# A prefetch hint for the closing branch of every engine's loop, in a cross-attention and mixture-of-experts kernel

## The chip, the cores and the metric

The kernel runs on one core of one Trainium2 chip. The time is the device time of one execution in microseconds (us); the number for a kernel is the median of its runs. Besides, one execution was profiled, and all rows of the profile come from that one.

The engines are TensorE (PE, with its weight loads as PEld), VectorE (DVE), ScalarE (ACT), GpSimd (POOL) and SyncE (SP). A "q" behind the name (PEldq, SPq) marks an instruction of that engine's sequencer: a wait, a branch, the issue of a DMA.

## What is computed

The reference is one layer of cross-attention and one layer of top-1 routed experts, each on a layer norm and each added to its input. Cut to its core:

```python
# x: (128, 128, 256), ctx: (128, 128, 192), 16 heads of 16
def xattn(x, context, Wq, Wk, Wv, Wo):
    q, k, v = heads(x @ Wq), heads(context @ Wk), heads(context @ Wv)
    attn = softmax(einsum('bhid,bhjd->bhij', q, k) * 0.25)      # the mask is all ones
    return merge(einsum('bhij,bhjd->bhid', attn, v)) @ Wo

def ffn(x, Wg, bg, W1, b1, W2, b2):                              # 16 experts, 1024 slots each
    score = softmax(xf @ Wg + bg); gate, idx = max(score), argmax(score)
    pos = place of the token within its expert; keep = pos < 1024
    h = relu(buf @ W1 + b1); y = h @ W2 + b2                     # per expert, 256 -> 1024 -> 256
    return where(keep, y[idx, pos] * gate, 0)

x = x + xattn(layernorm(x), ctx, ...)
x = x + ffn(layernorm(x), ...)
```

## The kernel before

The program has two phases, `attention_phase` and `expert_phase`. In each, every engine has its own instruction stream, written as a function of a step; the engines meet only at semaphores.

**The attention phase** works on groups of four sequences (512 tokens), 32 groups. A step number `c` runs from -3 to 32, and the work of one group is spread over several steps. In step `c` the engines prepare group `c + 2` (transposes, queries and keys, their split into three bf16 parts), take the row maxima of group `c + 1`, and do scores, softmax and the output of group `c`. The three parts of queries and keys go to DRAM and come back stacked over the partitions, as `Qs` and `Ks`, so that one matmul of 97 or 99 rows gives a score of full precision.

What is in a step, in the order of the queues:

- SyncE (lines 319 to 377): waits for `parts_stored` (the parts of group `c + 1` are in DRAM) and for `s2_done` (all scores by key of the step before); issues six DMAs into `Qs` (L329), three into `Ks` (L332) and the mask row (L336). Then it waits for `mparts_ready` and issues the two rows of negated maxima `Mparts` of group `c` into `Qs` (L342). Then come the load of `xr`, the store of finished rows, the stores of the parts of group `c + 2` (L362) and the next inputs (L369).
- TensorE (`step` of its block): first `between_scores` (rest of the group before, values, transposes, the transpose of the maxima for `Mparts`, three of the four queries-and-keys products), then the interleaved `scores_by_key` (L995), `scores_by_query` (L1012) and `weigh_values` (L1026). The first `scores_by_key` waits for `mrows_loaded`, so for the landing of `Mparts`.
- The maxima come from VectorE (L625), the exponentials from ScalarE (L539), the low part from GpSimd (L422).

The helper `steps` (L126) writes the code of each engine: the steps -3 to 0 in line, then a loop of 13 iterations with two steps each (an odd one, then an even one: 1 and 2, up to 25 and 26), then the steps 27 to 32 in line. The loop's closing branch, L131 in the profile, so lies between an even step and the next odd one. Each engine has its own loop and its own branch; nothing synchronises them there.

**The expert phase** runs over 32 halves of an expert (512 slots each), two matmul layers per half with weights and activations split into high and low parts. Its helper `halves` (L1142) writes the halves -1 to 3 in line, then a loop of 6 iterations with four halves each (L1148), then the last four in line.

In both helpers the loop is made by `eng.Fori(0, times)`: a register counts up, and a compare-and-branch at the end goes back to the loop's first instruction.

Of the kernel before, what the change touches and what calls it, by code (L numbers as in the profile page):

```python
# [51 lines left out]
NH = 2 * E  # L52
# [73 lines left out]
def steps(eng, do, chain=None, first=-3, loop=(1, 13), last=NG):  # L126

    start, times = loop
    for c in range(first, start):
        do(Step(c))  # L130
    with eng.Fori(0, times) as j:  # L131
        if chain:
            chain.enter(j)
        do(Step(start, j))
        do(Step(start + 1, j))
        if chain:
            chain.leave(times)
    for c in range(start + 2 * times, last + 1):
        do(Step(c))


def attention_phase(nc, io, dr, sem, both):

    with ExitStack() as ctx:
# [147 lines left out]
        def _(sp):  # L292
# [26 lines left out]
            def step(st):  # L319
# [52 lines left out]
                if st.c == NG - 2 and st.j is None:  # L372
# [4 lines left out]
                    load_weights(nc, io, both, sp, slice(0, 1))  # L377

            steps(sp, step)
            for p in range(2):  # L380
                wait_apart(sp, x1_stored[p], 16 * NG // 2)
# [7 lines left out]
        def _(pool):  # L389
# [20 lines left out]
            def step(st):  # L410
# [31 lines left out]
                if st.has(-1):  # L442
# [3 lines left out]
                    for b in range(G):  # L446
# [3 lines left out]
                        ).then_inc(dispatched[p], 16)  # L450

            steps(pool, step, chain)

        @block.scalar
        def _(act):
# [35 lines left out]
            def step(st):  # L491
# [25 lines left out]
                for t in range(G + 1):  # L517
                    for k in range(4):
# [25 lines left out]
                        if t == 3 and k == 0 and st.has(-1):  # L544
                            act.wait_ge(oh_ready, st.n(1, 0))
                            nc.scalar.activation(expl[:], lg[:], ACT.Exp).then_inc(expl_done, 1)

            steps(act, step)

        @block.vector  # L550
# [527 lines left out]
def expert_phase(nc, io, dr, sem, both):  # L1078
    with ExitStack() as ctx:  # L1079
# [64 lines left out]
        def halves(eng, do, first=-1):  # L1144

            for c in range(first, 4):
                do(Half(c))
            with eng.Fori(0, NH // 4 - 2) as j:  # L1148
                for c in range(4):
                    do(Half(4 + c, j))  # L1150
            for c in range(NH - 4, NH):
                do(Half(c))
# [3 lines left out]
        @block.sync  # L1156
        def _(sp):
            def load_expert(st, d):
                q = st.expar(d)
                e = bass.ds(st.expert(1, d), 1)  # L1160
                load_weights(nc, io, both, sp, e)
                sp.dma_start(b2[q][:], io["L0_ffn_b2"][e].broadcast_to([P, D])).then_inc(b2_loaded[q], 16)

            sp.dma_start(rows[0][:], rows_in[0]).then_inc(rows_loaded[0], 16)
            sp.dma_start(b2[0][:], io["L0_ffn_b2"][0:1].broadcast_to([P, D])).then_inc(b2_loaded[0], 16)
            sp.dma_start(rows[1][:], rows_in[1]).then_inc(rows_loaded[1], 16)
            wait_apart(sp, w_ready, 1)
            load_expert(Half(2), 0)

            def do(st):  # L1170
                if st.has(2, NH):
                    p = st.par(2)
                    wait_apart(sp, out_ready, st.n(1, 0, 1))
                    q = bass.ds(st.n(1, 2), 1)
                    sp.dma_start(rows[p][:].rearrange("p (q s) n -> p q s n", q=1),
                                 rows_in[q].rearrange("q p s n -> p q s n")).then_inc(rows_loaded[p], 16)
                if st.c % 2 == 1 and st.has(3, NH):
                    wait_apart(sp, w_ready, st.expert(1, 3))
                    load_expert(st, 3)

            halves(sp, do, first=0)
            for p in range(2):
                wait_apart(sp, scattered[p], 16 * NS * NH // 2)

        @block.gpsimd
        def _(pool):
            def do(st):
                if st.has(0, NH):
                    p = st.par(0)
                    wait_apart(pool, out_ready, st.n(1, 0, 1))  # L1190
                    for s in range(NS):
                        nc.gpsimd.indirect_dma_start(  # L1192
                            out=out2d, out_offset=bass.IndirectOffsetOnAxis(ap=ids[p][:, s:s + 1], axis=0),
                            in_=yo[p][:, s, :], in_offset=None, bounds_check=NT - 1, oob_is_err=False,
                        ).then_inc(scattered[p], 16)

            halves(pool, do)

        @block.scalar
        def _(act):  # L1200
# [33 lines left out]
            def do(st):  # L1234
# [5 lines left out]
                if st.c % 2 == 0 and st.has(2, NH):  # L1240
                    high_of_weights(st, 2)

            halves(act, do)

        @block.vector
# [158 lines left out]
```

## Time and profile before

| | us |
|---|---|
| median of 3 runs | 2447.78 |
| lowest and highest | 2447.22, 2449.06 |
| profiled execution, first to last instruction (span) | 2436.5 |
| median of the runs less the span | 11.3 |
| TensorE matmuls busy in the span | 1978.5 (81%) |
| VectorE, ScalarE, GpSimd busy | 1407.7, 1155.1, 649.8 |

The span is the profiled execution's own time; what lies around it (start and end of a program) is in the runs' times and not in the span. A busy share is an average over the two phases, which have different limits, so rows of single stretches are used below. A matmul's record is as long as its way through the engine, so records overlap; gaps are what tells. The granted clock (PEclk) is TensorE's clock as a share of 2.4 GHz; it has two levels here, 1.0 (2.4 GHz) and 0.5 (1.2 GHz), and a value between is a mean over a stretch.

### The profile page before, as it was taken

How to read it: one execution, taken by the hardware profiler on the slowest of the kernel's cores; microseconds unless marked ns; L12 is line 12 of the kernel's file. 1: busy time of each engine (PE TensorE's matmuls, PEld its weight loads, DVE VectorE, ACT ScalarE, POOL GpSimd, SP SyncE). 2: the span in 40 equal slices, each digit the busy share in tenths (PEclk: the TensorE clock that was granted, in tenths of full speed). 3: DMA queues.
4: the chain of work that ended last, by engine and by line, in shares of the span. 5: the costliest groups of instructions: out<-in, count | busy, mean ns of one | idle time of the engine just before them, and what ended most of it. 6: DMA issues, size and time to landing. Idle time of an engine off the chain costs nothing. (4 is left out here: it accounts for less than half of the span.)

```text
span 2436.5 us, 50244 instructions
## 1 busy us (share of the span) xinstructions
PE 1978.5 (81%) x17795; PEld 1664.9 (68%) x17795; DVE 1407.7 (58%) x3499; ACT 1155.1 (47%) x2049; POOL 649.8 (27%) x676
## 2 busy tenths in 40 slices
PE   3577867867878678678786888586999999999998
PEld 3456656655666566566665666465899898998997
DVE  6356655655666466566664666454656655655663
ACT  2244434544544355345443454343655546555553
POOL 3023322423333233333432333110221111112122
PEclk8588878988889789798897888786999999999999
DMA  9987866777667767776786667622222223223220
GB/s 245 230 178 153 151 144 153 155 147 142 158 147 146 152 157 151 144 152 156 151 153 142 155 149 126 132 81 69 90 95 101 89 72 121 86 67 122 71 90 32
DMA packets 203689, 320.11 MB, mean 131 GB/s; under 512 B 16966, under 2 KB 185535, under 8 KB 197392
## 3 DMA queue, kind: packets, MB, share of 16 engines
q1 hardware_dynamic: 191248, 286.32, 51.3%
q0 software_dynamic: 12288, 31.48, 5.6%
q8 instruction: 130, 2.13, 0.4%
q14 instruction: 23, 0.19, 0.0%
HBM read 201.04 MB, written 118.00 MB: 131 GB/s over the span
## 5 line engine op out<-in xcount | busy, mean ns | idle before, releaser
L625 DVE TENSOR_REDUCE M<-psS 128x4 f32<-128x512 f32 x512 | 350.4, 687 | 414.7 <-PE psS L1012 401.0
L539 ACT ACTIVATE PT<-psS,group_scale 128x512 f32<-128x512 f32 x512 | 344.1, 696 | 393.8 <-PE psS L995 390.7
L995 PE MATMUL psS<-Qs,Ks 99*128 99x128 bf16 x2048 | 220.9, 236 | 286.1 <-DMA Qs<-Mparts 279.1
L995 PEld LDWEIGHTS psS<-Qs,Ks 99*128 99x128 bf16 x2048 | 154.1, 106 | 331.0 <-issue 224.0
L422 POOL TENSOR_TENSOR parts<-deep,parts 128x512 bf16<-128x512 f32 x128 | 148.5, 1161 | 640.2 <-ACT parts L468 640.2
L1192 POOL DMA_INDIRECT out_dram<-yo,ids x128 | 134.4, 1050 | 634.3 <-DVE yo L1310 603.6
L1227 ACT ACTIVATE hf<-psH,bias 128x512 f32<-128x512 f32 x256 | 176.6, 690 | 263.6 <-PE psH L93 227.8
L91 PE MATMUL psY<-w_high,h_high 128*128 128x256 f32 x1024 | 288.7, 282 | 0.0
L92 PE MATMUL psY<-w_high,h_low 128*128 128x256 f32 x1024 | 286.4, 280 | 0.0
L93 PE MATMUL psY<-w_low,h_high 128*128 128x256 f32 x1024 | 285.9, 279 | 0.0
L1252 DVE TENSOR_TENSOR h_low<-hf,h_high 128x512 fp32r<-128x512 f32 x256 | 177.3, 692 | 149.1 <-ACT h_high L1230 149.1
L1012 PE MATMUL psS<-Ks,Qs 97*128 97x128 bf16 x2048 | 223.5, 237 | 19.3 <-DMA Ks<-maskrow_dram 16.7
L1026 PE MATMUL psAV<-PT,V 128*32 128x128 f32 x4096 | 212.2, 286 | 0.4 <-ACT OT L530 0.4
L91 PE MATMUL psH<-xeT_high,w_high 128*128 128x512 f32 x512 | 202.6, 396 | 1.4 <-DVE xeT_low L1252 1.4
L93 PE MATMUL psH<-xeT_low,w_high 128*128 128x512 f32 x512 | 202.3, 395 | 0.0
L92 PE MATMUL psH<-xeT_high,w_low 128*128 128x512 f32 x512 | 202.2, 395 | 0.0
L91 PEld LDWEIGHTS psY<-w_high,h_high 128*128 128x128 f32 x1024 | 192.4, 188 | 1.5
L92 PEld LDWEIGHTS psY<-w_high,h_low 128*128 128x128 f32 x1024 | 192.2, 188 | 1.5
L93 PEld LDWEIGHTS psY<-w_low,h_high 128*128 128x128 f32 x1024 | 191.8, 187 | 0.0
L1012 PEld LDWEIGHTS psS<-Ks,Qs 97*128 97x128 bf16 x2048 | 148.7, 107 | 52.2 <-issue 25.3
L447 POOL DMA_INDIRECT rows_dram<-xr,sloti x128 | 129.6, 1012 | 182.4 <-issue 109.8
L1230 ACT ACTIVATE h_high<-psH,bias 128x512 fp32r<-128x512 f32 x256 | 174.4, 681 | 0.0
(187 smaller groups left out, 4283.6 us busy)
## 6 DMA issues: line engine op xcount, KB each, us to landing
Qs<-qparts_dram SPq DMA_DIRECT2D x192, 256.0 KB, 9.5
qparts_dram<-parts SPq DMA_DIRECT2D x64, 384.0 KB, 5.4
kparts_dram<-parts SPq DMA_DIRECT2D x64, 384.0 KB, 2.8
Ks<-kparts_dram SPq DMA_DIRECT2D x32, 768.0 KB, 19.0
rows_dram<-empty_row SPq DMA_DIRECT2D x16, 1040.0 KB, 16.8
rows<-rows_dram SPq DMA_DIRECT2D x32, 520.0 KB, 3.7
wide<-in_x SPq DMA_DIRECT2D x32, 512.0 KB, 4.2
Ks<-kparts_dram SPq DMA_DIRECT2D x32, 512.0 KB, 20.6
```

The lines of the kernel that those rows point to most:

```text
L91: nc.tensor.matmul(out, a[0], b[0], start=first, stop=False)
L92: nc.tensor.matmul(out, a[1], b[0], start=False, stop=False)
L93: return nc.tensor.matmul(out, a[0], b[1], start=False, stop=last)
L422: nc.gpsimd.tensor_tensor(part[:, c, 2, :], rest[i], part[:, c, 1, :], ALU.subtract).then_inc(low_ready, 1)
L539: nc.scalar.activation(PT[t % 2][:, 4 * k:4 * k + 4, :], psS2[k % 2][:], ACT.Exp, scale=group_scale[st.par(0)][:, t:t + 1]).then_inc(exp_d ...
L625: nc.vector.tensor_reduce(M[:, t, 4 * k:4 * k + 4], psS1[k % 2][:], AX_X, ALU.max).then_inc(max_done, 1)
L995: last = nc.tensor.matmul(psS2[k % 2][:, i, :], Ks[p][0:r, h, t * S:(t + 1) * S], Qs[p][0:r, h, t * S:(t + 1) * S], start=True, stop=True)
L1012: last = nc.tensor.matmul(psS1[k % 2][:, i, :], Qs[p][0:r, h, t * S:(t + 1) * S], Ks[p][0:r, h, t * S:(t + 1) * S], start=True, stop=True)
L1026: last = nc.tensor.matmul(psAV[32 * i:32 * i + 32, k, :], V[st.par(0)][:, t - 1, h * VW:h * VW + 32], PT[(t - 1) % 2][:, h, :], start=True ...
L1227: nc.scalar.activation(hf[m % 2][:], psH[m % 4][:], ACT.Relu, bias=bias[p][:, m:m + 1]).then_inc(hf_kept, 1)
L1230: nc.scalar.activation(h[0][:, m, :], psH[m % 4][:], ACT.Relu, bias=bias[p][:, m:m + 1]).then_inc(h_high_ready, 1)
L1252: return nc.vector.tensor_tensor(part, whole, high.bitcast(F32), ALU.subtract)
```

## The change

Both loops are built by the library's own function with `hint_back_edge=True`. [...] The closing branch stays, and so do the number of iterations and all else in the loops. In the attention phase this is 13 hints per engine, in the expert phase 6.

```diff
@@ -128,7 +128,7 @@
     start, times = loop
     for c in range(first, start):
         do(Step(c))
-    with eng.Fori(0, times) as j:
+    with eng.bass.Fori(0, times, engines=(eng.engine,), hint_back_edge=True) as j:
         if chain:
             chain.enter(j)
         do(Step(start, j))
@@ -1145,7 +1145,7 @@
 
             for c in range(first, 4):
                 do(Half(c))
-            with eng.Fori(0, NH // 4 - 2) as j:
+            with eng.bass.Fori(0, NH // 4 - 2, engines=(eng.engine,), hint_back_edge=True) as j:
                 for c in range(4):
                     do(Half(4 + c, j))
             for c in range(NH - 4, NH):
```

## Rows read from the trace of the kernel before

**Rows 1.** The page, part 2: TensorE's busy tenths and granted clock, 40 slices.

```profile
PE   3577867867878678678786888586999999999998
PEclk8588878988889789798897888786999999999999
```

**Rows 2.** Line 131: count, duration ns min/median/max, first and last start us.

```profile
L131 PEldq COMPARE_BRANCH  x13: 83/8899/11033, 240.7 to 1411.7; - x13
L131 DVEq COMPARE_BRANCH  x13: 50/56/67, 242.5 to 1413.4; - x13
```

**Rows 3.** Line 131 on TensorE's queue, 430 to 1300 us, then 337 to 338.

```profile
L131 PEldq COMPARE_BRANCH  x9: 8609/8930/11033, 437.0 to 1215.6; - x9
...
L131 PEldq COMPARE_BRANCH  x1: 236/236/236, 337.7 to 337.7; - x1
```

**Rows 4.** Timeline of TensorE, stalled back edge: start us, us, operation [idle before].

```profile
533.47 0.43 PE L1026 MATMUL psAV<-PT,V 128*32 128x128 f32 x8
541.46 0.69 PE L861 MATMUL psO<-ident,On 128*128 128x128 f32 x2 [7.56 <-issue]
```

**Rows 5.** DMA queues, 532.4 to 541.4 us: packets, MB, share of engines.

```profile
q8 instruction: 2, 0.03, 2.5%
```

**Rows 6.** Line 1148 (expert loop) on TensorE's queue, columns as in rows 2.

```profile
L1148 PEldq COMPARE_BRANCH  x6: 76/210/242, 1865.1 to 2332.8; - x6
```

**Rows 7.** Windows, expert loop: length, busy us (count) by engine, PEclk, DMA, GB/s.

```profile
1865.00:2333.00 468.00, 468.00 (x3044) 423.48 (x3044) 280.57 (x521) 262.14 (x400) 82.25 (x80) 1.00 0.28 91
```

**Rows 8.** Waits of TensorE over the span: us in total, times, longest us.

```profile
PE psS L995 <- DMA Qs<-Mparts: 279.1, 30, 16.6
PE psO L861 <- issue: 77.6, 10, 9.9
```

**Rows 9.** Timeline of SyncE's queue, an unstalled step, then a stalled one.

```profile
336.25 2.66 SPq L329 DMA_DIRECT2D Qs<-qparts_dram  x6
...
344.58 1.15 SPq L342 DMA_DIRECT2D Qs<-Mparts  x2
...
435.57 2.65 SPq L329 DMA_DIRECT2D Qs<-qparts_dram  x6
...
454.18 1.86 SPq L342 DMA_DIRECT2D Qs<-Mparts  x2
```

**Rows 10.** Timeline of TensorE: first scores, stalled step, then an even one.

```profile
461.58 0.39 PE L995 MATMUL psS<-Qs,Ks 99*128 99x128 bf16 x4 [0.50 <-DMA Qs<-Mparts]
...
508.26 0.60 PE L995 MATMUL psS<-Qs,Ks 99*128 99x128 bf16 x4 [11.62 <-DMA Qs<-Mparts]
...
514.72 0.39 PE L995 MATMUL psS<-Qs,Ks 99*128 99x128 bf16 x4
```

**Rows 11.** Windows, stack issue to first scores: ten stalled, three unstalled steps.

```profile
sum 267.90, PE 171.48 PEld 144.54 DVE 126.97 ACT 83.17 POOL 62.16; mean PE 17.15 PEld 14.45 DVE 12.70 ACT 8.32 POOL 6.22
...
sum 79.80, PE 44.68 PEld 37.01 DVE 38.21 ACT 24.23 POOL 19.77; mean PE 14.89 PEld 12.34 DVE 12.74 ACT 8.07 POOL 6.59
```

**Rows 12.** Windows, first scores to next stack issue: same steps.

```profile
658.80:678.90 20.10, 19.97 (x280) 15.31 (x280) 16.20 (x46) 14.70 (x27) 9.64 (x9) 1.00 0.54 179
755.80:777.30 21.50, 21.11 (x280) 16.52 (x280) 16.37 (x46) 14.76 (x27) 9.63 (x9) 0.92 0.50 167
sum 207.20, PE 205.15 PEld 158.16 DVE 164.15 ACT 147.62 POOL 99.97; mean PE 20.52 PEld 15.82 DVE 16.41 ACT 14.76 POOL 10.00
...
362.80:386.10 23.30, 23.25 (x280) 18.59 (x280) 16.51 (x46) 14.79 (x27) 9.56 (x9) 0.83 0.46 152
sum 68.50, PE 67.66 PEld 53.68 DVE 49.48 ACT 44.29 POOL 28.75; mean PE 22.55 PEld 17.89 DVE 16.49 ACT 14.76 POOL 9.58
```

**Rows 13.** Windows, whole steps: ten stalled, four odd unstalled, twelve even.

```profile
sum 475.10, PE 376.64 PEld 302.70 DVE 291.11 ACT 230.78 POOL 162.14; mean PE 37.66 PEld 30.27 DVE 29.11 ACT 23.08 POOL 16.21
...
sum 198.00, PE 149.13 PEld 120.32 DVE 115.28 ACT 91.33 POOL 58.61; mean PE 37.28 PEld 30.08 DVE 28.82 ACT 22.83 POOL 14.65
...
sum 596.60, PE 449.45 PEld 363.85 DVE 350.29 ACT 273.74 POOL 193.96; mean PE 37.45 PEld 30.32 DVE 29.19 ACT 22.81 POOL 16.16
```

## The prediction

> **What bounds the kernel now.** I read the page's engine shares first. In the 40 slices TensorE's busy share falls in two halves: the attention phase up to about 1660 us, where TensorE has gaps and its granted clock goes up and down, and the expert phase after it, where both are near full [rows 1]. So there are two questions: what a loop's closing branch costs in each phase, and whether that cost lies on the path.
>
> The branch has a record of its own. In the loop of `steps` it runs 13 times on each engine. On VectorE it takes 50 to 67 ns; on TensorE the median is 8,899 ns, the longest 11,033, the shortest 83 [rows 2]. In order of time, the 12 taken TensorE branches are ten of 8.6 to 11.0 us (at 240.7 us, and the nine from 437.0 to 1215.6) and two of 236 ns (at 337.7 and 1312.9; one of them is shown); the last, not taken, is the 83 ns one [rows 3]. The work queued before the branch still runs, then TensorE stands still for 7.56 us, put down to "issue", so to no semaphore; two packets of the instruction queue fall in that stall [rows 4, 5]. So ten back edges stall on code that is not there; this is what a prefetch hint can take away. VectorE, ScalarE, GpSimd and SyncE have nothing to gain in either loop. In the expert loop TensorE's branch takes 76 to 242 ns, and between 1865 and 2333 us TensorE is busy for 468.00 of 468.00 us: nothing to gain there either [rows 6, 7].
>
> What sets the time of an attention step: SyncE issues the stack loads (`Qs`, `Ks`) of the next group, then the two `Mparts` rows of this group; TensorE does `between_scores` and must then wait for `Mparts` before the first `scores_by_key`. That wait is TensorE's largest, 279.1 us in 30 waits [rows 8]. The last scores release the next step's stack loads (`s2_done`), and the circle closes. So a step is two stretches: from the stack loads' issue to the first scores, and from the first scores to the next issue.
>
> **The first stretch does not shrink when the stall goes.** In a stalled step the stack loads start at 435.57 and `Mparts` is issued at 454.18, 18.6 us later, because the stall delays the maxima; the scores start at 461.58, 26.0 us after the loads [rows 9, 10]. In the unstalled odd step the loads start at 336.25, `Mparts` goes out at 344.58, only 8.3 us later, and the scores start at 362.8, 26.6 us after [rows 9]. Issued 10 us earlier, it arrives no earlier, for it is queued behind megabytes of stack. Over all ten stalled steps the first stretch sums to 267.9 us, 26.8 each; over three unstalled steps with the same place in the pair (the loop's two, and the first after it) 79.8 us, 26.6 each [rows 11]. So of 8.9 us of stall at most 0.2 us per step shows. The cover is TensorE's wait for `Mparts`: 11.62 us in a step without a stall, 0.50 us in a stalled one [rows 10]. If the DMA had been 9 us faster, the stall would be on the path.
>
> **The second stretch grows when the stall goes.** In the ten stalled steps it sums to 207.2 us, 20.7 each; in the three unstalled ones to 68.5 us, 22.8 each [rows 12]. The matmuls are the same, 280 of each kind. What differs is the granted clock: 1.00 in a typical stalled step, 0.83 in the unstalled one. The order of idleness explains it. Without the stall TensorE finishes `between_scores` early and then waits 11.62 us at one stretch; the clock falls to 1.2 GHz and the first scores run at it: the group of four matmuls takes 0.60 us at 508.26 and 0.39 us again at 514.72 [rows 10]. With the stall the long idle lies ahead of `between_scores`, the slow clock is spent on that work, under the cover of the DMA, and the scores start at 2.4 GHz. The whole steps say the same: ten stalled ones sum to 475.1 us (47.51 each), the four unstalled odd ones to 198.0 us (49.50 each), the twelve even steps, which have no branch ahead of them, to 596.6 us (49.72 each) [rows 13].
>
> **The sum.** (a) Ten stalls go on TensorE, ten times about 8.7 us. On the path this is worth the first stretch's difference, 26.8 less 26.6, so 0.2 us each: 2 us gained. (b) Ten scoring stretches go from 20.7 to 22.8 us: 2.1 us each, 21 us lost. Both together I take from the whole steps: 10 x (49.50 - 47.51) = 19.9 us lost. The bounds: with the even steps' 49.72 it is 22.1 us; with the pairs, where an even step behind an unstalled one took 49.5 and 49.6 us and not 49.72, some 2 us less, so 18. (c) The hint itself is one more instruction at the top of each of 13 + 6 iterations on five engines. No row shows one; the nearest is VectorE's branch, 50 to 67 ns [rows 2], so 19 x 0.06 = 1.2 us per engine if it were all exposed, and nothing where the engine waits afterwards anyway, as all five do in a step. In the expert loop TensorE's sequencer passes a 0.2 us branch without a gap in the matmuls, which shows that it runs ahead; I take 0. Below nothing it can't be. (d) The instruction packets that the hints may save or add are two in the stall shown, where the stack's transfers fill the queues anyway: nothing. Against the profiled execution: 2436.5 us span + 19.9 = 2456.4; the runs' median, 2447.8, lies 11.3 us over the span, so 2447.8 + 19.9 = **2467.7 us**, 0.8% slower.
>
> [...]
>
> **Rivals.** (1) *The stall counts in full, the kernel is faster.* If the scores started earlier by what TensorE gains, 10 x 8.66 us (8.9 less the 0.24 of a branch that hits) = 87 us: 2361 us. It decides from the point where the first stretch is bound by TensorE and not by the stack loads. Against it: both unstalled back edges in the loop, 26.6 us each. For it: in the stalled step shown TensorE had only 0.50 us of wait left, so the cover is nearly used up. In full 3%; together with a smaller gain (the clock stays up in the wait for `Mparts`, which leaves the 2 us of (a) and the 0.7 us by which the ten stalled stretches are over the shortest, 20.0, so 9 us) 7%. (2) *The hint does not take*: the branches still stall, or the fetch is only moved to the loop's second block of code, so that TensorE idles as long as before ahead of its scores. Time unchanged, 2448 us; 10%. [...] (3) *Half of the stall stays*, 4.4 us: the remaining wait is some 7.6 us, still long enough in the rows for the clock to fall, but the slow time in the scores is shorter (a stalled step at a clock of 0.92 took 21.5 us) [rows 12]: about 10 x 1 us, 2458 us; 7%. (4) *The hint disturbs the expert loop*, whose code now stays resident, so that each of 5 taken back edges costs the 8.9 us of the attention loop with nothing to cover it: 19.9 + 44.5, 2512 us; 4%.
>
> **How the numbers follow.** Forecast 72%. About 0.2%, 4.9 us, is what a measurement here can tell from no change. Slower: forecast, (3) and (4), 83%. Same: 10%. Faster: 7%. The forecast's own range is 18 to 22 us with the spread of single steps (46.3 to 50.1), so 2460 to 2474; to leave out no more than 2 in 10 the range takes in (2) and (3): 2446 to 2475.
>
> **What would show it.** The TensorE branch at L131 takes about 0.24 us at all 12 back edges; "issue" before `psO` L861 vanishes from TensorE's waits; the wait for `Mparts` grows from 279 to some 375 us; the first stretch stays at 26.6 us; the granted clock of the odd steps' scores falls to about 0.85 and they take 22.8 us; the expert phase stays as it is. I am wrong if the first stretch shrinks below 26 us, or if the odd steps' scores keep 20 us without a stall ahead of them.

## The result, and the profile after

The changed kernel takes 2466.79 us (median of 4 runs, 2459.01 to 2470.2) against 2448.42 us (4 runs, 2447.22 to 2449.84) for the kernel before beside it: a ratio of 1.0066, 95% interval 1.0048 to 1.0084. It is slower by 18.4 us. The profiled run took 2470.2 us, its span is 2468.4 us, its mean granted clock 0.878.

First the branches. The view groups the control instructions of the loop line L131 (columns: line, engine's sequencer, operation, count, shortest/median/longest ns, first to last start), and after it the expert loop's line L1148; kernel after:

```profile
L131 PEldq BRANCH_PREFETCH_HINT  x13: 31/31/45, 148.1 to 1339.8; - x13
L131 DVEq BRANCH_PREFETCH_HINT  x13: 39/39/56, 149.8 to 1341.5; - x13
L131 PEldq COMPARE_BRANCH  x13: 80/216/253, 250.7 to 1438.3; - x13
L131 DVEq COMPARE_BRANCH  x13: 55/61/90, 252.4 to 1440.0; - x13
...
L1148 PEldq COMPARE_BRANCH  x6: 80/216/230, 1895.7 to 2363.4; - x6
```

TensorE's branch had a median of 8,899 ns and a maximum of 11,033 [rows 2]; now none is over 253 ns. VectorE's and the expert loop's have hardly moved (medians of 61 ns against 56, and of 216 against 210) [rows 2, 6]. The change did what it says, and the hint costs 31 ns on TensorE. There is one in each iteration, 13 at L131 and 6 at L1148 on each of the five engines, with medians of 31 to 46 ns; in the attention loop it starts 0.06 us (TensorE) to 0.20 us (VectorE) behind the closing branch before it. The instruction queue's line on the page says the same (packets, MB, share), 130 packets before; kernel after:

```profile
q8 instruction: 40, 0.66, 0.1%
```

Now TensorE's waits (us in total, times, longest), kernel after, beside [rows 8]:

```profile
PE psS L995 <- DMA Qs<-Mparts: 369.6, 30, 17.7
```

The 77.6 us of "issue" before `psO` L861 are gone, and the wait for `Mparts` has grown by 90.5 us, from 279.1. The idle time was not removed, it moved. TensorE's and SyncE's timelines of one step show where to (start, duration, instruction, idle before it in brackets); kernel after, step 7, the stalled step of [rows 9], SyncE first:

```profile
447.40 2.66 SPq L329 DMA_DIRECT2D Qs<-qparts_dram  x6
...
455.74 1.15 SPq L342 DMA_DIRECT2D Qs<-Mparts  x2
```

```profile
474.13 0.60 PE L995 MATMUL psS<-Qs,Ks 99*128 99x128 bf16 x4 [11.85 <-DMA Qs<-Mparts]
474.53 0.63 PE L1012 MATMUL psS<-Ks,Qs 97*128 97x128 bf16 x4
...
481.46 0.39 PE L1012 MATMUL psS<-Ks,Qs 97*128 97x128 bf16 x4
```

`Mparts` is issued 8.3 us after the stack loads instead of 18.6 [rows 9], and the scores still start 26.7 us after them (26.0 in this step before, 26.8 on average over the ten stalled steps [rows 11]). What has changed is that 11.85 us of idleness now stand directly ahead of the scores, so the first 7 us of them run at 0.6 us a group of four instead of 0.39, at a granted clock of 0.50 from 474.1 to 481.0 us.

The same over all 12 odd steps of the loop from step 3 on (the steps with a branch ahead of them), by windows (columns as in [rows 11]): a scoring stretch and the sum of twelve; then the sum of the twelve first stretches, and of the twelve whole steps. Kernel after:

```profile
474.10:497.20 23.10, 22.91 (x280) 18.21 (x280) 16.43 (x46) 14.72 (x27) 9.56 (x9) 0.84 0.47 153
...
sum 277.70, PE 276.04 PEld 219.46 DVE 197.88 ACT 177.30 POOL 114.84; mean PE 23.00 PEld 18.29 DVE 16.49 ACT 14.78 POOL 9.57
```

```profile
sum 320.30, PE 178.74 PEld 147.87 DVE 151.69 ACT 96.53 POOL 79.36; mean PE 14.89 PEld 12.32 DVE 12.64 ACT 8.04 POOL 6.61
```

```profile
sum 598.00, PE 454.78 PEld 367.33 DVE 349.56 ACT 273.83 POOL 194.20; mean PE 37.90 PEld 30.61 DVE 29.13 ACT 22.82 POOL 16.18
```

First stretch 320.3 / 12 = 26.7 us (26.8 in [rows 11]); scores 277.7 / 12 = 23.1 us (20.7 in [rows 12]), clock 0.84 in the one shown; whole step 49.8 us (47.5 in [rows 13]).

**Where the 32 us of the two spans are.** I cut both spans at the issue of step 1's stack loads, of step 27's, and at the first and last branch of the expert loop.

| us | before | before, run again | after |
|---|---|---|---|
| up to step 1's stack loads | 140.1 | 139.8 | 149.2 |
| the loop's 26 steps | 1270.1 | 1272.7 | 1287.7 |
| step 27 to the first expert branch | 454.8 | 454.6 | 458.8 |
| expert loop | 467.7 | 467.7 | 467.7 |
| the rest | 103.7 | 103.7 | 104.9 |
| span | 2436.5 | 2438.7 | 2468.4 |

The loop has 15.0 to 17.6 us of it. The first line's 9 us are not the change's: nothing in front of the loop was edited, and the piece takes 137.9 us in a second trace of after and varies from 137.3 to 149.2 us over all traces. SyncE's timeline shows a store of that piece that takes longer, some 4 of the 9 us, here in before and then in after:

```profile
95.43 27.52 SPq L309 DMA_DIRECT2D rows_dram<-empty_row  x5
```

```profile
100.83 31.37 SPq L309 DMA_DIRECT2D rows_dram<-empty_row  x5
```

### The profile page after: what moved, and what is told of

Same layout as the page of the kernel before. It is cut to its first block and busy times, and to the rows that moved or that the text cites. A ratio compares the mean times of both kernels' runs of the same rounds, so it can differ in the third digit from the quotient of the medians.

```text
span 2468.4 us, 50339 instructions
## 1 busy us (share of the span) xinstructions
PE 1980.0 (80%) x17795; PEld 1665.2 (67%) x17795; DVE 1406.8 (57%) x3499; ACT 1152.3 (47%) x2049; POOL 650.2 (26%) x676
## 5 line engine op out<-in xcount | busy, mean ns | idle before, releaser
L995 PE MATMUL psS<-Qs,Ks 99*128 99x128 bf16 x2048 | 227.2, 241 | 377.1 <-DMA Qs<-Mparts 369.6
L1012 PEld LDWEIGHTS psS<-Ks,Qs 97*128 97x128 bf16 x2048 | 154.0, 109 | 50.0 <-issue 25.3
## 6 DMA issues: line engine op xcount, KB each, us to landing
Ks<-kparts_dram SPq DMA_DIRECT2D x32, 768.0 KB, 18.4
rows_dram<-empty_row SPq DMA_DIRECT2D x16, 1040.0 KB, 18.8
Ks<-kparts_dram SPq DMA_DIRECT2D x32, 512.0 KB, 20.7
```

What stands on the lines that cost most here:

```text
L995: last = nc.tensor.matmul(psS2[k % 2][:, i, :], Ks[p][0:r, h, t * S:(t + 1) * S], Qs[p][0:r, h, t * S:(t + 1) * S], start=True, stop=True)
L1012: last = nc.tensor.matmul(psS1[k % 2][:, i, :], Qs[p][0:r, h, t * S:(t + 1) * S], Ks[p][0:r, h, t * S:(t + 1) * S], start=True, stop=True)
```

## The experiments

The theory: the stall was covered by TensorE's wait for `Mparts`; without it that wait stands in one piece ahead of the scores, the clock falls, and the scores run slow. Rivals: the hinted instructions themselves, or hints on other engines, cost the time (A); removing the fetches disturbs the DMA or the rest of the kernel (B); what matters is not the clock but that `Mparts` and the other engines' work come earlier or later (C).

**1. The kernel before, unchanged, once more.** No edit.

> The kernel before, unchanged, profiled a second time. The profiled execution of before has a span of 2436.5 us where its runs have a median of 2447.8 us; that of the changed kernel has 2468.4 us where its own time was 2470.2 us. If what lies outside the span is about 2 us in both, the profiled execution of before was about 9 us shorter than a usual one, and this second one has a span near 2446 us, with the difference in the steps ahead of the loop (8.9 us between the two traces at the loop's start). My theory of the loop asks for the same as before in the loop: at most 12 back edges, most of them with a TensorE branch of 8.6 to 11 us, and 47.5 us for each step behind one. If the first rival holds (the difference of the two kernels lies ahead of the loop and not in it), the thirteen pairs of steps take about as long here as in the changed kernel, 1288 us instead of 1270.

One run: 2440.5 us, span 2438.7, so the span expected was missed by some 7 us, and the loop's 1272.7 us is 2.6 off the first trace's. Ten edges stalled again (8.7 to 10.5 us), two did not (about 236 ns), and those were others: ahead of steps 7 and 17, not 5 and 25. So which edge hits is not fixed in the code. The step behind an edge that hit took 49.1 and 48.3 us here. The ten steps behind a stall took 48.1 us on average (46.5 to 50.3), not the 47.5 that I had expected from the first trace, as five of them had some low clock in their scores. So what a stall spares a step is less sure than [rows 13] made it look: 1.2 to 2.3 us, taking 47.5 and 48.1 us for the stalled steps and 49.3 to 49.8 for the odd steps of all traces with the hint and nothing else.

**2. The hint on TensorE's attention loop alone.**

```diff
-    with eng.bass.Fori(0, times, engines=(eng.engine,), hint_back_edge=True) as j:
+    with eng.bass.Fori(0, times, engines=(eng.engine,), hint_back_edge=eng.engine == mybir.EngineType.PE) as j:
...
-            with eng.bass.Fori(0, NH // 4 - 2, engines=(eng.engine,), hint_back_edge=True) as j:
+            with eng.Fori(0, NH // 4 - 2) as j:
```

> Only TensorE's loop of the attention phase has the hint; the other four engines' loops, and the whole expert phase, are as before. Theory (the loss comes from TensorE's stall that goes): the whole of the change's loss, about 2466 us, ratio 1.007 to 1.008. Rival (the loss comes from the hint instructions on all engines, or from the loops' exits, where VectorE now stands still for 13.6 us): no stall on VectorE at the exit, and a time near before, 2448 to 2452 us.

2457.45 us (8 runs) against 2445.19: ratio 1.0047, 1.0025 to 1.0069. The loop took 1285.8 us, nearly after's 1287.7, with the scores of the odd steps at 22.8 us and of the even ones at 22.9. So TensorE's hint makes the loop's loss. The ratio is lower than the 1.007 I expected; the intervals of the two kernels overlap, and the trace has 3.4 us of the difference behind the loop: 456.6 and 103.7 us in the table's third and fifth lines, against 458.8 and 104.9.

**3. The hint on everything but that loop** (the same edit with `!=`, and the expert loop hinted).

> All hints but the one that matters by my theory: TensorE's loop of the attention phase has none, the other four engines' loops and the whole expert phase have theirs. Theory: TensorE's ten stalls stay, and so do the 47.3 us of the steps behind them; the time is that of before but for the loops' exits (VectorE's stall of 13.6 us at the exit of the attention loop, covered, so 0 to 3 us): ratio 0.999 to 1.002. Rival (the hints themselves, or their exits, cost the 16 to 20 us): ratio 1.005 to 1.008.

2444.48 us (12 runs) against 2439.58: 1.0016, 0.9997 to 1.0035. The loop took 1270.2 us, as before. TensorE's branches, then its waits:

```profile
L131 PEldq COMPARE_BRANCH  x13: 83/8808/9309, 245.3 to 1416.2; - x13
```

```profile
PE psS L995 <- DMA Qs<-Mparts: 251.8, 30, 18.0
PE psO L861 <- issue: 89.9, 12, 8.0
```

All 12 taken branches stalled (8.6 to 9.3 us), and 148 packets of instructions were fetched. Rival A falls for the loop; what it may be worth elsewhere is at most 0.35%.

**4. Idle time put back where the stall had it, with no fetch.** After's kernel, in which TensorE waits at the top of a step for the fourth of the six `Qs` loads. No work is added or taken away; only the place of the idle time changes. For the odd steps alone, then for all 26 of the loop:

```diff
+        paced = [sem(f"paced{i}") for i in range(2)]
...
-                                      dr["qparts"][p, a].rearrange("(d h) t -> d h t", h=H)).then_inc(stack_loaded[p], 16)
+                                      dr["qparts"][p, a].rearrange("(d h) t -> d h t", h=H)).then_inc((paced if i == 3 else stack_loaded)[p], 16)
...
+                if st.j is not None and st.c == 1:
+                    pe.wait_ge(paced[st.par(1)], st.half(16, 1, 16))
```

(Where the kernel waited for 160 of `stack_loaded` it now waits for 144, and for 16 of `paced`. `st.c == 1` is the odd one of the two steps that the loop's code has; for all steps the condition is `st.j is not None` alone.)

> The changed kernel, with a wait at the top of every odd step of the loop on TensorE alone: it starts between_scores only when the fourth of the six loads into Qs has landed (10.9 us after the first one's issue, where a stalled step of before resumed at 10.3). So the idle time is back in its old place, without a fetch and with all hints. Theory (what the stall gave was the place of the idle time, ahead of work that is covered): odd steps back to 46.6 to 47.5 us and a clock of 1.00 in most of their scores, so 12 to 13 odd steps with 2 to 3 us less: 2466 less 26 to 38, 2430 to 2440 us. Rival (the loss is a cost of the hint or of fetching): the time stays at 2466 us. Rival (the stall helps by pacing the DMAs): no such gain unless the first stretch gets shorter than 26.6 us.

> As the kernel with the wait in odd steps, but in all 26 steps of the loop. Theory: every step's scores start with the clock at 1.00 and take 20.0 to 20.7 us instead of 22.4 to 23.2: 26 steps with 2.3 to 2.9 us less, 2466 less 60 to 75, 2391 to 2406 us, faster than before by 2%, although TensorE only waits longer. Rival (the first stretch becomes TensorE's): between_scores ends after the landing of Mparts at 26.5 us; then the first stretch grows to 28 us and half of the gain goes: 2425 us.

Odd steps: 2423.5 us (6 runs), 0.9915, 0.989 to 0.994; all steps: 2400.31 us (6 runs), 0.9819, 0.9795 to 0.9844. Both against the 2445.19 us of before; the first is 6 us faster than I had expected. A wait that no data needs, added to after, makes it faster than before itself. TensorE's timeline of the version with the wait in all steps, step 7:

```profile
431.66 0.43 PE L1029 MATMUL psAV<-PT,V 128*32 128x128 f32 x8
440.72 0.68 PE L863 MATMUL psO<-ident,On 128*128 128x128 f32 x2 [8.63 <-DMA Qs<-qparts_dram]
443.76 1.05 PE L893 MATMUL psS<-ident,xn 128*128 128x128 f32 x4
...
447.20 0.60 PE L893 MATMUL psS<-ident,xn 128*128 128x128 f32 x4
```

The clock falls in those 8.63 us too (0.50 from 440.7 to 443.8 us), but the work behind them (1.05 us for a group of four that takes 0.60 again 3.4 us later) is `between_scores`, which has time. The scores follow at full clock (1.00 from 458.0 to 478.5 us). Odd scores of the version with the wait in odd steps (columns as above, one step and the sum of twelve), then the even ones of the version with the wait in all:

```profile
558.80:579.00 20.20, 20.05 (x280) 15.31 (x280) 16.77 (x47) 14.68 (x27) 10.86 (x10) 1.00 0.56 175
...
sum 242.70, PE 240.95 PEld 183.40 DVE 200.48 ACT 176.19 POOL 129.13; mean PE 20.08 PEld 15.28 DVE 16.71 ACT 14.68 POOL 10.76
```

```profile
599.50:619.50 20.00, 19.87 (x280) 15.25 (x280) 16.56 (x47) 14.64 (x27) 10.40 (x10) 1.00 0.55 177
...
sum 246.80, PE 244.16 PEld 189.35 DVE 196.83 ACT 176.54 POOL 120.67; mean PE 20.35 PEld 15.78 DVE 16.40 ACT 14.71 POOL 10.06
```

20.2 us (23.1 in after) and 20.6 us (22.4 in after), while the first stretches stayed at 26.6 and 26.5. No instructions are fetched in either loop from step 3 on (the traces have no packet of the instruction queue between 241.4 and 1389.7 us), so rival B falls: the odd steps get their short scores back without one. The wait moves the idle time, and with it `Mparts`, which goes out 18.3 to 18.8 us after the stack loads in the steps with the wait; so rival C stands until experiments 6 and 8, where no wait is moved. What is missing from 20.0 us is in single steps that still have 1.9 us or more of idle time ahead of their scores and a low clock in them (with the wait in all steps, the scores that begin at 551.1 took 21.6 us at 0.92).

**5. The same wait without the hint** (the kernel before, with the wait in all 26 steps).

> The wait for the fourth load into Qs at the top of all 26 steps, without any hint. A stalled branch resumes at 10.3 us after the stack loads' issue, the wait ends at 10.9: the stall should vanish in the wait. Theory: the time of the kernel with the wait and the hints, 2400 us, give or take 5; the hint is then worth nothing. If the stall added to the wait (the rival: fetching starts only when the wait is over, which can't be as the branch lies ahead of it), the ten stalled steps would lose 8 us each, 2480 us.

2419.46 us (6 runs) against 2439.58: 0.9905, 0.9874 to 0.9935. The expectation missed by 19 us: I had held the hint for worth nothing once the wait is there, and it is worth about 0.9%. The loop took 1255.9 us, against 1229.7 with the hint. The trace has two parts to it: the first stretch is 1.1 us longer over a pair of steps, and the even scores take 21.9 us, not 20.6. Steps 6 and 10 (first stretch and scores of each; the clock is the first of the last three columns):

```profile
384.90:412.90 28.00, 17.66 (x128) 14.86 (x126) 13.01 (x38) 8.49 (x19) 6.59 (x8) 0.80 0.88 134
412.90:435.70 22.80, 22.41 (x280) 17.72 (x280) 16.52 (x46) 14.78 (x27) 9.55 (x9) 0.87 0.49 157
579.00:605.70 26.70, 17.98 (x128) 15.20 (x126) 12.54 (x37) 8.47 (x18) 5.82 (x8) 0.81 0.90 140
605.70:625.70 20.00, 19.87 (x280) 15.26 (x280) 16.59 (x47) 14.63 (x27) 10.44 (x10) 1.00 0.56 178
```

Where the stack lands late (step 6, 28.0 us), TensorE idles again before the scores, and they run at 0.87; where it does not (step 10), they run at 1.00. What comes late goes with where the instruction packets fall. In the stalled odd stretches of before the second one comes at about 7 us, and the fourth `Qs` load landed some 0.9 us later (11.8 to 11.9 us after the issue on average over the odd steps of before's two traces, 11.0 in after's), the last load of the stack, the mask row, 0.3 to 0.4 us later. In the even stretches of this version only one packet lies, at 20.3 to 21.0 us. On average over these steps the `Qs` loads landed as in the version with the hint (the last at 15.2 us in both), and three of the six loads that landed behind the packet came 0.8 to 1.0 us later: the second `Ks` load at 24.6 us against 23.8, the mask row at 26.7 against 25.8, the second `Mparts` load, which the scores wait for, at 27.3 against 26.4. The other three came 0.1 to 0.2 us later. So one packet goes with the delay of the even steps; that it causes it was not tested.

**6. The idle time filled instead of moved.** 44 matmuls without use (ones by ones, 512 columns, into a buffer that the scores overwrite) ahead of the wait for `Mparts`, first with the hint, then without:

```diff
+                if t == 0 and k == 0 and st.j is not None:
+                    pe.wait_ge(rest_ready, st.n(4, 2, 1))
+                    for _ in range(WARM):
+                        nc.tensor.matmul(psS2[0][:].rearrange("p g s -> p (g s)"), ones[:],
+                                         ones[:].rearrange("p (g n) -> p g n", g=1).broadcast_to([P, G, P]), start=True, stop=True)
```

> The changed kernel, with 44 idle-filling bf16 matmuls of 512 columns (some 9.4 us at 2.4 GHz) ahead of the first scores in the loop's steps, in a bank that the scores overwrite; their products are not used. They fill TensorE's wait for Mparts and leave the order and the time of everything else. This tells the clock from pacing: no wait is moved. Theory (the 2.2 to 2.9 us are the price of the clock that falls in the wait): clock 1.00 in the scores, 20.0 to 20.7 us for them, 26 steps with 2.3 to 2.9 us less: 2391 to 2406 us, as with the wait at the top of all steps. Rival (what helps is that the maxima and Mparts go out later, or that the other engines' work moves): the scores keep 22.8 us or the time stays over 2450 us.

> The kernel before, so without hints, with the same 44 idle-filling matmuls. Behind a stall of 8.9 us TensorE had 0.1 to 2.7 us of wait left, so the filling of 9.4 us runs over the landing of Mparts by 7 to 9 us. Theory: in this kernel the stall is on the path, and the hint is worth 10 to 12 times 7 to 9 us: 2395 + 70 to 105, so 2465 to 2500 us. The loop's code grows from 1,720 to 1,896 records, so all 12 taken back edges may stall. Rival (the stall would stay covered whatever TensorE does in its wait): the same time as with the hint, 2391 to 2406 us.

With the hint 2426.92 us (12 runs), 0.9944, 0.9924 to 0.9964, against 2439.58: faster than before, but 21 us over the upper end of what I had expected. The filler was too short: 1.5 to 2.8 us of idle time are left ahead of the scores. The end of a first stretch, TensorE's timeline:

```profile
500.32 1.89 PE L990 MATMUL psS<-ones 128*128 128x512 bf16 x8
504.55 0.41 PE L1001 MATMUL psS<-Qs,Ks 99*128 99x128 bf16 x4 [2.34 <-DMA Qs<-Mparts]
504.79 0.60 PE L1018 MATMUL psS<-Ks,Qs 97*128 97x128 bf16 x4
505.14 0.78 PE L92 MATMUL psA<-cT_high,wk_high 96*128 96x512 f32 x1
```

Here 2.34 us of idleness are left, and the second group runs at 0.60 us. (The first, at 0.41, does not: the fall comes within the scores, at 504.81 us.)

Without the hint the same filler gives 2488.99 us (6 runs), 1.0193, 1.0161 to 1.0226. Here TensorE has no slack left and the stall lands on the path. Its timeline, then the sum of the twelve odd first stretches:

```profile
551.44 0.69 PE L862 MATMUL psO<-ident,On 128*128 128x128 f32 x2 [7.50 <-issue]
...
569.77 6.21 PE L990 MATMUL psS<-ones 128*128 128x512 bf16 x28
575.81 0.39 PE L1001 MATMUL psS<-Qs,Ks 99*128 99x128 bf16 x4
```

```profile
sum 411.10, PE 318.83 PEld 225.88 DVE 154.38 ACT 100.46 POOL 79.26; mean PE 26.57 PEld 18.82 DVE 12.87 ACT 8.37 POOL 6.61
```

34.3 us each, against 26.6 with the hint, and no idle time ahead of the scores. The filler starts 24.7 us into these stretches on average, 14.7 with the hint: 10.0 us later, by the stall and by the work behind it, which runs at a granted clock of 0.50 for a while (551.4 to 557.0 us in this step). The 2.2 us of idle time that the hinted version has left take up a part, and 7.7 us lengthen the stretch, 92 us in twelve. The scores give some of that back: with no idle time ahead of them the odd ones take 20.1 us, not 21.1. All 12 taken branches stalled (8.8 to 9.2 us), but so they did in experiments 3 and 5 with no filler in the loop: that the longer code does it is not shown. Between the two versions the hint is worth 62 us. So the first rival of the prediction describes a real case, and its deciding point (TensorE, not the stack, binds the stretch) is where it said; the kernel before isn't there.

**7. After's kernel again, with more runs.** No edit.

> The changed kernel once more, beside the kernel before on the same chip, with more runs than the first measurement had. The runs of the kernel before have spread from 2431 to 2455 us so far, and the first ratio of the change, 1.0066 (1.0048 to 1.0084), rests on four runs of each. Theory: the loop alone gives 15 to 18 us, VectorE's and TensorE's loop exits another 3 to 6, so 18 to 24 us, ratio 1.007 to 1.010. If it lands under 1.005, the traces of the changed kernel are longer than its usual run.

2456.11 us (6 runs) against 2436.73: 1.0074, 1.0052 to 1.0096, as expected. Odd scores 22.8, even scores 22.9 us; the loop's 26 steps took 1284.5 us.

**8. Both together: the version that beats both kernels.** The hint on TensorE's attention loop alone, the wait in steps 1 to 29 and five matmuls of filler; beside it 49 of them and no wait.

```diff
+WARM = 5
...
+                if t == 0 and k == 0 and (st.j is not None or 27 <= st.c < 30):
...
+                if (st.j is not None or 27 <= st.c < 30):
+                    pe.wait_ge(paced[st.par(1)], st.half(16, 1, 16))
```

> The version that the experiments point to: the hint on TensorE's attention loop alone, the wait for the fourth load into Qs at the top of the steps 1 to 29 (so of three more than the loop has), and five idle-filling matmuls (1.1 us) ahead of their first scores, as the steps with about 2 us of idle time left there still had 3.4 us or 6.8 us of low clock in the scores. Theory: scores of 20.0 to 20.2 us in all these steps, first stretch 26.6: 46.7 us a step where the kernel with the wait alone had 47.2, so 13 us less in the loop, 6 us less in the three steps after it, 4 us less at the loops' exits: 2400 less 23, 2370 to 2385 us. Rival (the clock falls from the idle time at the top alone and stays down): no better than 2395 us.

> The hint on TensorE's attention loop alone and no wait at the top; 49 idle-filling matmuls instead of 44 in the steps 1 to 29, some 10.4 us, which leaves 0.8 to 1.8 us of idle time ahead of the scores instead of 1.5 to 2.8. Theory (44 gained less than expected because the 2 us that were left still let the clock fall): most steps' scores at 20.0 to 20.5 us, 2427 less 20 to 35 us, 2390 to 2407 us. Rival (the filling itself costs the clock, or the loop's code is now too large for its hint, so that stalls come back): 2427 us or more.

Wait and five: 2373.56 us (5 runs), 0.9749, 0.973 to 0.9768, against 2436.73. Filler alone: 2384.63 us (6 runs), 0.9789, 0.9765 to 0.9812. The first is as expected, the second 5 us better. The end of a first stretch of the former, and the sum of its twelve odd scoring stretches:

```profile
582.93 1.25 PE L992 MATMUL psS<-ones 128*128 128x512 bf16 x5
584.58 0.40 PE L1003 MATMUL psS<-Qs,Ks 99*128 99x128 bf16 x4 [0.40 <-DMA Qs<-Mparts]
584.82 0.39 PE L1021 MATMUL psS<-Ks,Qs 97*128 97x128 bf16 x4
```

```profile
sum 241.40, PE 239.71 PEld 183.49 DVE 196.86 ACT 175.71 POOL 122.98; mean PE 19.98 PEld 15.29 DVE 16.40 ACT 14.64 POOL 10.25
```

20.1 us per step, with no low clock in any of the 24 scoring stretches. In the loop the filler alone is even the faster one (1161.9 us for steps 2 to 26, against 1167.1, and 1237.2 in after); its scores take 20.1 us in all 24 steps too, with no wait moved and `Mparts` issued early, so rival C falls: it is the clock. What makes this version 11 us slower all the same is mainly one step, the first behind the loop: step 27 takes 58.8 us, against 46.6 with the wait. TensorE's timeline there:

```profile
1365.91 1.12 PE L892 MATMUL psS<-ident,xn 128*128 128x128 f32 x4 [11.99 <-issue]
```

11.99 us put down to "issue" behind the exit of the hinted loop, in a step that has 49 fillers and so no slack to cover them. With 44 fillers in the loop alone TensorE stood 11.04 us at the same place, and step 27, without fillers, took 48.7 us. So the first steps behind a hinted loop are better left without a filler; that version was not built.

All kept traces on one line each (mean us of the odd and of the even steps of the loop, from step 3 on):

| version | scores, odd | scores, even | first stretch, odd / even | time against before |
|---|---|---|---|---|
| before | 21.1 | 22.9 | 26.8 / 26.8 | 1 |
| before, second trace | 21.3 | 22.9 | 26.9 / 26.7 | - |
| after | 23.1 | 22.4 | 26.7 / 26.7 | 1.0066 |
| after, second trace | 22.8 | 22.9 | 26.6 / 26.6 | 1.0074 |
| hint on TensorE alone | 22.8 | 22.9 | 26.8 / 26.6 | 1.0047 |
| hint elsewhere | 21.4 | 22.7 | 26.7 / 26.8 | 1.0016 |
| after, wait in odd steps | 20.2 | 22.5 | 26.6 / 26.7 | 0.9915 |
| after, wait in all | 20.6 | 20.6 | 26.7 / 26.5 | 0.9819 |
| before, wait in all | 20.6 | 21.9 | 27.0 / 27.4 | 0.9905 |
| after, 44 fillers | 21.1 | 22.2 | 26.6 / 26.6 | 0.9944 |
| before, 44 fillers | 20.1 | 21.3 | 34.3 / 26.5 | 1.0193 |
| TensorE's hint, wait and 5 fillers | 20.1 | 20.1 | 26.5 / 26.6 | 0.9749 |
| TensorE's hint, 49 fillers | 20.1 | 20.1 | 26.5 / 26.3 | 0.9789 |

The first stretch is 26.3 to 27.0 us in all of them but two places: 34.3 where TensorE binds it, and 27.4 in the even steps with the wait and no hint. The time is made in the scores.

## Why the prediction was right

- **The stalls go (step a).** Right: all 12 taken branches at 216 to 253 ns, "issue" before L861 gone. The prediction named some 375 us for the wait for `Mparts`; it is 369.6.
- **The first stretch does not shrink.** Right: 26.7 us. `Mparts` lands just behind the stack: in the two steps of [rows 9] its second load landed 0.7 us (unstalled) and 0.5 us (stalled) behind the mask row, the stack's last, so 17.6 and 6.7 us after its issue; the nine loads ahead of the mask row have 3.1 MB. Experiment 6 shows the cover by taking it away: then 7.7 us of a stall of 8.8 us show in the stretch. So the stall has its price where TensorE binds the stretch (62 us between the two versions with filler), and not in the kernel before.
- **The second stretch grows (step b).** Right in kind and place: 23.1 us in the odd steps of the first trace of after and 22.8 in the second, 22.8 foretold; the whole odd steps 49.8 and 49.3, 49.5 foretold. Experiment 4 shows that the place of the idle time decides, and the fillers of experiments 6 and 8, which leave `Mparts` where it was, that it does so through the clock.
- **The loop's sum.** 19.9 us was foretold, with 18 to 22. The loop took 1270.1 and 1272.7 us in the two traces of before, 1287.7 and 1284.5 in those of after, so 12 to 18 us more. Two terms were off. In the first trace of after the twelve odd steps lost 24 us, more than the 19.9, but the even steps, which I had taken as unchanged, gained 7: their scores took 22.4 us, not 22.9. In the second they took 22.9, so this is the spread of the clock's falls from run to run, as far as two traces tell, and not an effect of the change. And the 47.5 us of a stalled step were on the low side: it is 48.1 in the other trace of before, and in that of experiment 3, where all 12 edges stalled. With 48.1 the same sum gives 14 us.
- **The hint (step c).** Its 31 ns on TensorE and 39 on VectorE, below the 50 to 67 I had bounded it with, vanish in the loop. What I missed is the end of a hinted loop, where VectorE stands still behind the last iteration's closing branch, which is not taken. The first packet of the instruction queue since 247.0 us starts within that stall, at 1448.2 us, so I read it as a fetch of the code behind the loop. VectorE's timeline, kernel after, where the loop ends:

```profile
1441.11 0.42 DVE L618 BATCH_NORM_STATS2 st<-wide 128x6 f32<-128x256 f32 x1
1455.14 0.43 DVE L618 BATCH_NORM_STATS2 st<-wide 128x6 f32<-128x256 f32 x1 [13.62 <-issue]
```

  In before both stand together in one row without a gap. It cost little here: `Mparts` went out 20.8 us after the stack loads, and step 27 took 49.7 us, 49.1 before. But it was not covered as in the loop. Its first stretch took 28.9 us, 26.3 before, with no idle time left ahead of the scores, and these then ran at full clock, 20.8 us and not 22.8: what was lost ahead came back behind. Experiment 8 has the same kind of stall on TensorE at its full price. The third and fifth lines of the first table are 4 and 1.2 us higher in after. In the third the rise lies behind step 30: from its stack loads to the first expert branch it is 306.3 us in before, 310.0 in after, 310.0 to 310.4 in four of the five other traces with hints on the other engines and in the expert loop (308.7 in the fifth), and 305.8 to 307.8 in the six other traces without. The fifth line is 103.7 us in all traces whose expert loop has no hint on TensorE, and 104.7 to 104.9 in those that have it: 1.0 to 1.2 us. Both go with the hints outside TensorE's attention loop; that the fetch at a loop's end is the reason was not tested.
- **The packets (step d).** "Nothing" was wrong by a little: without them the last load of the stack lands 0.3 to 0.4 us earlier in the odd steps (experiment 5); the first stretch shows 0.1 us of it. They all go, not two an edge: with the hint no packet of that queue lies between 247.0 and 1448.2 us. In the stall of [rows 5] the queue of the loads took 95.6% of the DMA engines' time, that of the instructions 2.5%.
- **The base.** I took 11.3 us of work outside the span into the median. Each run whose span is known is 1.8 to 2.1 us over it (after's profiled one 2470.2 against 2468.4), so the profiled execution of before was merely one of the shorter ones. The forecast came out right in its mechanism, and its loss of 19.9 us is near the 18.4 and 19.4 us measured. That 2467.7 lies within 1 us of 2466.8 is luck: the loop's term was 2 to 8 us high, some 5 us at the loops' ends were missing, and the piece ahead of the loop alone varies by 12 us from run to run.
- **The rivals.** The branch records refute 2, 3 and 4 (no edge stalls, none in part, and the expert loop takes its 467.7 us; in before q8, the queue of [rows 5], has no packet from 1865 to 2333 us). The first stretch refutes 1, and the clock did not stay up.

## What to carry to other kernels

Before a stall is taken away, look for what TensorE does in the time gained: if it waits for a transfer, the idle time only moves, and here it moved from ahead of work with slack to ahead of the work that sets the end, which then ran at a granted clock of 0.50 for 7.4 us a step. Where idle time can't be removed, its place can be chosen: a wait put in front of the work that has slack, and a few matmuls without use just ahead of the critical ones, gave 2.5%. There the hint pays: it is worth 0.9% beside the wait, and 62 us beside 44 fillers, where in the kernel as it was it costs 0.7%. A stall that is a loss in one version can be worth 62 us in the next, so such an edit is to be tried again whenever the balance has changed.

## What the runs showed of the hardware

- The granted clock has two levels in all 13 traces, 1.0 and 0.5. At 0.5 matmuls of 512 columns start 0.427 us apart (before, 509.6 to 511.8 us), so 1.2 columns a ns; at 1.0 the fillers of 512 columns start 0.216 us apart, so 2.37 a ns. The 1.2 and 2.4 GHz named ahead of the result are these two rates.
- The price of a low clock: a scoring stretch takes 20.0 to 21.0 us with none in it, mostly 20.1, and about 0.4 us more for each us of it (23.1 us with 7.4 us of low clock in after's odd steps, 21.1 with 2.3 in before's).
- Small gaps count. Over steps 3 to 26 of the 13 traces, no scoring stretch with up to 1.4 us of idle time directly ahead of it had a low clock in it; of the 86 with 1.4 to 2.8 us, 56 had one, mostly for 3.4 or 6.8 us, and 30 had none (2.34 us and a low clock in the row of experiment 6). So 44 fillers, 9.7 us, gained 32 us in steps 2 to 26 (1205.2 us against 1237.2), where 49 gained 75 (1161.9).
- TensorE's taken branch without a hint mostly stalls 8.6 to 11.0 us, 10 or 12 times in 12, and which ones don't differs from run to run; with a hint it never did, in eight traces (longest 258 ns).
- An engine can stand still at the exit of a hinted loop: 13.62 us on VectorE in after, and 11.99 us on TensorE with 49 fillers, which lengthened that step by 12 us. It did not stand there in experiment 2, where the loop has no fillers.
- Instruction packets go with later loads: with three of them in a first stretch the fourth load of the stack lands 0.9 us later and the last 0.3 to 0.4; with one, at 20.3 to 21.0 us, three of the six loads that land behind it come 0.8 to 1.0 us later. That the packets are the cause was not tested.
